# Graph transformer in one kernel: the adjacency built from bf16 one-hots, the weight in three bf16 parts, and a counts buffer that lies target by chunk

## The chip, the cores and the metric

One core of a Trainium2 chip runs the whole computation as one program. The metric is the device time in microseconds (us) from start to end. The engines are PE (TensorE, matmuls; PEld its weight loads), DVE (VectorE), ACT (ScalarE), POOL (GpSimd) and SP (SyncE, which here only starts transfers).

## The reference

Two layers of a graph network over 3125 nodes with 256 features and 100000 edges (src, dst, weight), sorted by dst. Cut to what matters here:

```
# layer 0: weighted sum over a node's edges
act_neighbor = segment_sum((xn @ W_neighbor)[src] * edge_weight[:, None], dst)
x = x + xn @ W_self + act_neighbor + bias + mix0(xn);   x = x + experts0(layernorm(x))
# layer 1: unweighted sum, with degrees
out_deg = segment_sum(ones, src);  in_deg = segment_sum(ones, dst)
agg = segment_sum((xn * rsqrt(max(out_deg, 1)))[src], dst) * rsqrt(max(in_deg, 1))
x = x + elu(agg @ weight + bias) + mix1(xn);            x = x + experts1(layernorm(x))
```

## The kernel before

Nodes lie in NB = 25 blocks (chunks) of B = 125. For each block b of targets the kernel holds a dense adjacency: 125 sources by 25 source chunks by 125 targets. The sum over edges is then 25 matmuls that accumulate (`bank<-xg,w_adj`).

**Slots.** Ahead of layer 0 each target's edges are laid into SL = 64 slots, in three fields: source chunk, row in the chunk, weight. `make_slots` on DVE splits the weight into three bf16 parts that add up exactly; `turn_slots` on PE turns the fields (the three parts add up in one column range of `ps_agg`), `keep_slots` on ACT evicts 192 fp32 columns to the DRAM tensor `slots`. POOL loads a block of it back (`slots_in`).

**Adjacency of a block.** Two targets share a slot: 64 partitions of one and 64 of the other, HW = 2 * NB = 50 columns. DVE's `onehots` makes, for a group k of GJ = 16 slots (GR = 4 groups a block), `row_hot` (128 partitions, 16 x 125, is the source row equal to the column's number?), the second half of `col_hot` (16 x 50, is the chunk equal?) and its first half (16 x 50, the second half times the weight), all in fp32. PE's `adjacency(k, q)` multiplies four slots (QJ = 4) at a time: row_hot is stationary, col_hot's 100 columns move. An fp32 matmul is two instructions in the trace, so four slots are 8. ACT's `keep_adjacency` evicts the weighted half to `adj` (`w_adj<-bank`, fp32) and the unweighted half, the counts, to `count_cur` (`count_a<-bank` and `w_qc<-bank`, bf16, two buffers in turn). Both are written with a step of 128 elements between neighbours.

**Counts.** `keep_counts` stores a block's counts to DRAM for layer 1, and DVE's `out_degrees` sums them over the targets (L1521). In layer 1 POOL loads them back and casts them to fp32 (`adjacency_in`, L587), `w_adj<-count_a` and `w_adj<-w_qc`.

**The order of the work.** There is no scheduler: each engine runs its own list in the order of the code, and they meet at semaphores. PE's `aggregate(b)` builds block b + 1 (16 times `adjacency`) between the 25 matmuls of block b, and then waits for the tail's one-hots of b (`tails`: edges that the slots do not cover, one tile at least). Pairs of buffers hold row_hot and col_hot (`hot_full`, `hot_free`) and the PSUM banks (`adj_ps_full`, `adj_ps_free`). DVE's list for a block is: the second half (k = 2, 3) of b + 1, `out_degrees(b)`, `tails(b)`, the first half (k = 0, 1) of b + 2. Block 0 is built alone (`first_adjacency`), the next nine in a plain loop. The other fifteen are built in four steps of `layer0`, four blocks a step, mixed with the projection, the norm, the hidden layer and the gates of 625 nodes. There ACT's root for the norm stands in its list behind the eviction of the first half of a block (`agg(1, LO)`, then `root`), and so does the exponential of the gates (`agg(3, LO)`, then `exp`). Layer 1 has six plain blocks (NQ) and then four blocks a step.

Of the kernel before, what the change touches and what calls it, by code (L numbers as in the profile page):

```python
# [90 lines left out]
def program(nc, a, out):  # L91
    ctx = ExitStack()
    with ctx:
# [30 lines left out]
        slots = nc.dram_tensor("slots", (NB * 128, 3 * SL), F32).ap()  # L124
# [31 lines left out]
        row_hot = sb("row_hot", [128, 2, GJ, B])  # L156
# [38 lines left out]
        count_cur = [t[0:B, :].bitcast(BF16).rearrange("p (c d) -> p c d", c=NB) for t in (count_a, w_qc)]  # L195
# [18 lines left out]
        def cut(at, n, parts=B):  # L214
            return arena[0:parts, at:at + n]
# [300 lines left out]
        def _(pool):  # L516
# [65 lines left out]
            def adjacency_in(b):  # L582
# [4 lines left out]
                pool.tensor_copy(adj[b % 2], count_cur[b % 2]).then_inc(counts_copied, 1)  # L587
# [118 lines left out]
        def _(pe):  # L706
# [48 lines left out]
            def adjacency(k, q):  # L755
# [336 lines left out]
        def _(act):  # L1092
# [33 lines left out]
            def keep_adjacency(par, groups=ALL, new=False):  # L1126
# [5 lines left out]
                for k in groups:  # L1132
                    for q in range(GJ // QJ):
# [3 lines left out]
                        act.activation(wide(adj[par], g), ps[:, :, 0, :, :], ACT.Copy)  # L1137
                        last = act.activation(wide(count_cur[par], g), ps[:, :, 1, :, :], ACT.Copy)  # L1138
# [24 lines left out]
            def keep_slots(groups):  # L1163

                for g in groups:
                    for i in range(G):
# [4 lines left out]
                        chain(act.activation(slot_out[n % 2], ps_agg[:, 0:3 * SL], ACT.Copy))  # L1171
# [185 lines left out]
        def _(dve):  # L1357
# [136 lines left out]
            def onehots(half, par, groups):  # L1494
# [3 lines left out]
                for k in groups:  # L1498
# [5 lines left out]
                    src = [cur[:, n, j0:j0 + GJ].unsqueeze(2) for n in range(3)]  # L1504
                    tt(row_hot[:, k % 2, :, :], iota_all[:, :].unsqueeze(1).to_broadcast([128, GJ, B]),  # L1505
# [575 lines left out]
```

## Time and profile before

| | |
|---|---|
| three runs | 3417.4 us median, 3412.79 to 3418.47 |
| the profiled execution | 3412.11 us; its span is 3410.5 us |
| busy share of the span | PE 73%, PEld 58%, DVE 34%, ACT 32%, POOL 17% |
| mean granted clock of PE | 0.838 |

The span is from the first to the last instruction; the 1.6 us around it are the execution's start and end. A busy share is a mean over stages with different limits: where the kernel builds adjacency (about 454 to 1531 us) it says little about who waits for whom. A granted clock of 0.50 is PE's 1.2 GHz level, 1.00 the 2.4 GHz level.

### The profile page before, as it was taken

How to read it: one execution, taken by the hardware profiler on the slowest of the kernel's cores; microseconds unless marked ns; L12 is line 12 of the kernel's file. 1: busy time of each engine (PE TensorE's matmuls, PEld its weight loads, DVE VectorE, ACT ScalarE, POOL GpSimd, SP SyncE). 2: the span in 40 equal slices, each digit the busy share in tenths (PEclk: the TensorE clock that was granted, in tenths of full speed). 3: DMA queues.
4: the chain of work that ended last, by engine and by line, in shares of the span. 5: the costliest groups of instructions: out<-in, count | busy, mean ns of one | idle time of the engine just before them, and what ended most of it. 6: DMA issues, size and time to landing. Idle time of an engine off the chain costs nothing.

```text
span 3410.5 us, 39172 instructions
## 1 busy us (share of the span) xinstructions
PE 2484.1 (73%) x11905; PEld 1986.4 (58%) x11906; DVE 1166.1 (34%) x2489; ACT 1083.1 (32%) x1985; POOL 587.4 (17%) x482
## 2 busy tenths in 40 slices
PE   0455579987967869787489926588787877853887
PEld 0223368876756757666378814366565655642776
DVE  3233357765253544532100043202333233221111
ACT  2312157775544445542133321001111111111222
POOL 1222001010010010102112100131212121212544
PEclk9777669999879789897689968798788878776999
DMA  3222011111011010112322132321212112023443
GB/s 109 72 91 80 34 41 41 40 47 39 27 43 37 24 56 28 42 37 82 94 77 74 53 116 100 88 65 33 70 42 73 51 52 62 25 73 87 82 93 63
DMA packets 168994, 208.46 MB, mean 61 GB/s; under 512 B 59830, under 2 KB 137399, under 8 KB 168860
## 3 DMA queue, kind: packets, MB, share of 16 engines
q0 software_dynamic: 75168, 89.11, 11.3%
q1 hardware_dynamic: 80342, 88.80, 8.1%
q10 hardware_dynamic: 13350, 28.87, 2.4%
q8 instruction: 71, 1.16, 0.1%
q14 instruction: 63, 0.52, 0.0%
HBM read 114.91 MB, written 93.74 MB: 61 GB/s over the span
## 4 chain that ended last, share of the span: by engine, by line
PE 57%; DMA 15%; another core or an unknown queue 14%; DVE 4%; SPq 3%; ACT 3%; issue 3%; ACTq 0%; DVEq 0%; POOL 0%; POOLq 0%
PE bank L708 53%; DMA agg_rows<-agg_t 8%; PE bank L714 4%; DMA arena<-agg_rows 3%; DMA counts<-count_a 1%; SPq L478 1%; ACT t L1099 1%; SPq L395 1%; SPq L471 1%; DMA rows_b<-arena 0%; SPq L476 0%; DMA out_rows<-arena,ids_cur 0%; DVE arena L1824 0%; DMA w_qc<-counts 0%
## 5 line engine op out<-in xcount | busy, mean ns | idle before, releaser
L708 PE MATMUL bank<-xg,w_adj 125*125 125x256 f32 (+1 forms) x2500 | 664.6, 405 | 10.7 <-POOLq L71 10.7
L708 PE MATMUL bank<-arena,row_hot 128*125 128x100 f32 x3200 | 448.8, 289 | 115.3 <-remote 70.9
L708 PEld LDWEIGHTS bank<-arena,row_hot 128*125 128x125 f32 x3200 | 443.5, 206 | 152.0 <-issue 130.5
L708 PEld LDWEIGHTS bank<-xg,w_adj 125*125 125x125 f32 x2500 | 463.8, 198 | 77.0 <-issue 11.9
L714 PE MATMUL bank<-ident,arena 125*128 125x125 f32 x700 | 158.4, 351 | 409.2 <-remote 307.0
L714 PEld LDWEIGHTS bank<-ident,arena 125*128 125x128 f32 x700 | 95.8, 174 | 469.3 <-issue 464.6
L708 PE MATMUL bank<-t,w_h 128*128 128x250 f32 (+1 forms) x1184 | 329.6, 432 | 16.2 <-remote 10.6
L1137 ACT ACTIVATE w_adj<-bank 125x200 f32<-125x200 f32 x400 | 213.3, 533 | 334.7 <-PE bank L708 324.8
L1505 DVE TENSOR_TENSOR row_hot<-iota_all,arena 128x2000 f32<-128x2000 f32 x100 | 223.9, 2239 | 270.2 <-PE bank L708 263.9
L708 PEld LDWEIGHTS bank<-t,w_h 128*128 128x128 f32 x1184 | 232.4, 202 | 110.4 <-issue 58.7
L708 PE MATMUL bank<-w_adj,arena 128*125 128x256 f32 x1024 | 241.8, 394 | 0.0
L1138 ACT ACTIVATE count_a<-bank 125x200 bf16<-125x200 f32 x208 | 227.6, 1094 | 5.6 <-issue 5.6
L708 PEld LDWEIGHTS bank<-w_adj,arena 128*125 128x125 f32 x1024 | 197.6, 197 | 30.5
L1138 ACT ACTIVATE w_qc<-bank 125x200 bf16<-125x200 f32 x192 | 210.0, 1094 | 0.0
L1099 ACT ACTIVATE t<-bank 128x250 f32<-128x250 f32 (+1 forms) x225 | 90.9, 404 | 245.0 <-PE bank L714 237.9
L637 POOL DMA_INDIRECT out_rows<-arena,ids_cur x60 | 119.8, 1996 | 150.1 <-DVEq L1791 126.7
L655 POOL DMA_INDIRECT sorted_in<-arena,pos_cur x75 | 89.4, 1191 | 229.0 <-DVEq L1747 188.7
L1118 ACT ACTIVATE arena<-bank,b_col 128x375 f32<-128x375 f32 (+1 forms) x160 | 83.0, 522 | 118.0 <-PE bank L708 118.0
L608 POOL DMA_INDIRECT xg<-feat,edge_tail x50 | 72.4, 1448 | 276.5 <-DMA edge_tail<-in_edges 234.5
L1158 ACT ACTIVATE agg_t<-bank 125x256 f32<-125x256 f32 (+1 forms) x50 | 19.1, 383 | 315.5 <-DMA agg_rows<-agg_t 282.3
L575 POOL DMA_DIRECT2D arena<-slots x25 | 14.6, 586 | 580.7 <-DVEq L1515 412.0
L1789 DVE TENSOR_TENSOR arena<-bank,be 125x256 f32<-125x256 f32 x94 | 39.9, 425 | 213.1 <-PE bank L708 212.9
(312 smaller groups left out, 2989.7 us busy)
## 6 DMA issues: line engine op xcount, KB each, us to landing
sorted_in<-pad_rows POOLq DMA_DIRECT2D x16, 878.4 KB, 16.8
arena<-sorted_in SPq DMA_DIRECT2D x49, 251.0 KB
counts<-count_a ACTq DMA_DIRECT2D x13, 781.2 KB
count_a<-counts POOLq DMA_DIRECT2D x13, 781.2 KB, 7.7
counts<-w_qc ACTq DMA_DIRECT2D x12, 781.2 KB
w_qc<-counts POOLq DMA_DIRECT2D x12, 781.2 KB, 6.1
arena<-rows_b SPq DMA_DIRECT2D x5, 1875.0 KB
w_adj<-in_L_ffn_Wd POOLq DMA_DIRECT2D x8, 1024.0 KB
```

The lines of the kernel that those rows point to most:

```text
L395: sp.dma_start(x_big[:, 5 * i:5 * i + 5, :], xv[:, 5 * i:5 * i + 5, :]).then_inc(l_x, 16)
L608: pool.indirect_dma_start(xg[:, NB, 0:D], None, feat, bass.IndirectOffsetOnAxis(ap=idx_tail[:, 0:1], axis=0)).then_inc(tail_full, 16)
L637: pool.indirect_dma_start(out, rows_of, y_out[:, i, :], None, bounds_check=N - 1, oob_is_err=False, compute_op=ALU.add).then_inc(y_landed[ ...
L655: pool.indirect_dma_start(sorted_in, bass.IndirectOffsetOnAxis(ap=pos_cur[:, k, i:i + 1], axis=0), src[:, i, :], None).then_inc(scattered, 16)
L708: return pe.matmul(o, w, r, start=first, stop=last, skip_group_check=not check)
L714: return pe.transpose(ps[:, at:at + n], src, ident[0:n, 0:n])
L1099: chain(act.activation(t4[:, 0:n, B * i:B * i + B], ps_t[i % 2][:, 0:n * B].rearrange("p (k n) -> p k n", k=n), ACT.Copy))
L1118: last = act.activation(ht[:, slot + j, lo:hi], ps_h[half][:, 0:hi - lo], func, bias=b(j))
L1137: act.activation(wide(adj[par], g), ps[:, :, 0, :, :], ACT.Copy)
L1138: last = act.activation(wide(count_cur[par], g), ps[:, :, 1, :, :], ACT.Copy)
L1505: tt(row_hot[:, k % 2, :, :], iota_all[:, :].unsqueeze(1).to_broadcast([128, GJ, B]), src[1].to_broadcast([128, GJ, B]), ALU.is_equal)
L1789: chain(tt(y_out[:, i, :], ps_y[i][0:B, 0:D], be[:, e % 2, :], ALU.add))
```

## The change

The one-hots become bf16. `row_hot` gets 128 columns in place of 125 and compares with `iota_b`; the unweighted half of `col_hot` compares with `col_nb`; both are bf16. The weight stays in its three parts: the slots hold five bf16 fields, and DVE multiplies the unweighted one-hot with each part (one operation, three times the elements). PE multiplies a slot by three matmuls with the same stationary operand: 100 columns (unweighted and first part), then 50 and 50, which add the second and third part in PSUM. A bf16 matmul is one instruction in the trace. The counts' buffer is laid target by chunk, so that ACT writes 25 neighbouring elements, and DVE's sum and POOL's cast read with a step of 25.

```diff
-        slots = nc.dram_tensor("slots", (NB * 128, 3 * SL), F32).ap()
+        slots = nc.dram_tensor("slots", (NB * 128, 5 * SL), BF16).ap()
-        row_hot = sb("row_hot", [128, 2, GJ, B])
+        row_hot = sb("row_hot", [128, 2, GJ, 128], BF16)
+        iota_b, col_nb = sb("iota_b", [128, 128], BF16), sb("col_nb", [128, HW], BF16)
-        count_cur = [t[0:B, :].bitcast(BF16).rearrange("p (c d) -> p c d", c=NB) for t in (count_a, w_qc)]
+        count_cur = [t[0:B, :].bitcast(BF16).rearrange("p (d c) -> p d c", c=NB) for t in (count_a, w_qc)]
...
-                pool.tensor_copy(adj[b % 2], count_cur[b % 2]).then_inc(counts_copied, 1)
+                pool.tensor_copy(adj[b % 2], count_cur[b % 2].rearrange("p d c -> p c d")).then_inc(counts_copied, 1)
...
-                    last = mm(ps_adj[q % 2][0:B, 2 * HW * i:2 * HW * i + 2 * HW], x[:, QJ * q + i, :], y[:, QJ * q + i, :],
-                              True, True)
+                    o, j = ps_adj[q % 2][:, 2 * HW * i:2 * HW * i + 2 * HW], QJ * q + i
+                    mm(o, x[:, j, :], y[:, j, 0:2, :], True, False, False)
+                    mm(o[:, HW:], x[:, j, :], y[:, j, 2, :], False, False, False)
+                    last = mm(o[:, HW:], x[:, j, :], y[:, j, 3, :], False, True, False)
...
-                            o = ps_agg[:, SL * min(n, 2):SL * min(n, 2) + SL]
+                            o = ps_agg[:, SL * n:SL * n + SL]
...
-                        act.activation(wide(adj[par], g), ps[:, :, 0, :, :], ACT.Copy)
-                        last = act.activation(wide(count_cur[par], g), ps[:, :, 1, :, :], ACT.Copy)
+                        act.activation(wide(adj[par], g), ps[:, :, 1, :, :], ACT.Copy)
+                        kept = count_cur[par].rearrange("p (h j) c -> p j h c", h=2)[:, QJ * g:QJ * g + QJ, :, :]
+                        last = act.activation(kept, ps[:, :, 0, :, :], ACT.Copy)
...
-                        chain(act.activation(slot_out[n % 2], ps_agg[:, 0:3 * SL], ACT.Copy))
+                        chain(act.activation(slot_out[n % 2], ps_agg[:, 0:5 * SL], ACT.Copy))
...
-                    src = [cur[:, n, j0:j0 + GJ].unsqueeze(2) for n in range(3)]
-                    tt(row_hot[:, k % 2, :, :], iota_all[:, :].unsqueeze(1).to_broadcast([128, GJ, B]),
-                       src[1].to_broadcast([128, GJ, B]), ALU.is_equal)
-                    chain(tt(col_hot[k % 2][:, :, HW:], col_no[:, :].unsqueeze(1).to_broadcast([128, GJ, HW]),
+                    src = [cur[:, n, j0:j0 + GJ].unsqueeze(2) for n in range(2)]
+                    parts = cur[:, 2:5, j0:j0 + GJ].rearrange("p a j -> p j a").unsqueeze(3)
+                    y = col_hot[k % 2]
+                    tt(row_hot[:, k % 2, :, :], iota_b[:, :].unsqueeze(1).to_broadcast([128, GJ, 128]),
+                       src[1].to_broadcast([128, GJ, 128]), ALU.is_equal)
+                    chain(tt(y[:, :, 0, :], col_nb[:, :].unsqueeze(1).to_broadcast([128, GJ, HW]),
                              src[0].to_broadcast([128, GJ, HW]), ALU.is_equal))
-                    last = tt(col_hot[k % 2][:, :, 0:HW], col_hot[k % 2][:, :, HW:], src[2].to_broadcast([128, GJ, HW]), ALU.mult)
+                    last = tt(y[:, :, 1:4, :], y[:, :, 0:1, :].to_broadcast([128, GJ, 3, HW]),
+                              parts.to_broadcast([128, GJ, 3, HW]), ALU.mult)
```

No instruction changes its place. On PE, in `aggregate` of the first block, the list reads before (`arena` is col_hot, L71 a wait):

```order
L708 MATMUL bank<-arena,row_hot 125x100 x4
L708 MATMUL bank<-xg,w_adj 125x256
L71 ISA
L708 MATMUL bank<-arena,row_hot 125x100 x4
L708 MATMUL bank<-xg,w_adj 125x256 x2
L71 ISA
```

and now, for the same four slots and the chunks behind them:

```order
L710 MATMUL bank<-arena,row_hot 128x100
L710 MATMUL bank<-arena,row_hot 128x50 x2
L710 MATMUL bank<-arena,row_hot 128x100
L710 MATMUL bank<-arena,row_hot 128x50 x2
L710 MATMUL bank<-arena,row_hot 128x100
L710 MATMUL bank<-arena,row_hot 128x50 x2
L710 MATMUL bank<-arena,row_hot 128x100
L710 MATMUL bank<-arena,row_hot 128x50 x2
L710 MATMUL bank<-xg,w_adj 125x256 x2
L71 ISA
```

Four matmuls of the code have become twelve between the same waits. On DVE, at the second half of a block, the list reads before:

```order
L1505 TENSOR_TENSOR row_hot<-iota_all,arena 128x2000
L1507 TENSOR_TENSOR arena<-col_no,arena 128x16x50
L1509 TENSOR_TENSOR arena<-arena 128x16x50
L87 ISA
L71 ISA
L1521 TENSOR_REDUCE arena<-count_a 125x25
```

and now:

```order
L1512 TENSOR_TENSOR row_hot<-iota_b,arena 128x2048
L1514 TENSOR_TENSOR arena<-col_nb,arena 128x16x50
L1516 TENSOR_TENSOR arena<-arena 128x16x150
L87 ISA
L71 ISA
L1529 TENSOR_REDUCE arena<-count_a 125x25
```

The operations are as many as before; two of the three have more elements, and all operands have 16 bits.

## Rows read from the trace of the kernel before

**Rows 1.** The page, part 1: busy time of each engine.

```profile
PE 2484.1 (73%) x11905; PEld 1986.4 (58%) x11906; DVE 1166.1 (34%) x2489; ACT 1083.1 (32%) x1985; POOL 587.4 (17%) x482
```

**Rows 2.** Windows: the stretch, busy time by engine, granted clock, DMA share.

```profile
core 0: us, PE busy (x) PEld busy (x) DVE busy (x) ACT busy (x) POOL busy (x), PEclk, DMA share, GB/s
518.00:752.00 234.00, 223.57 (x1504) 199.79 (x1504) 175.15 (x209) 180.42 (x273) 26.79 (x25) 0.99 0.12 40
752.00:972.00 220.00, 176.48 (x991) 149.74 (x991) 102.88 (x156) 109.06 (x169) 10.04 (x12) 0.86 0.11 37
```

**Rows 3.** Groups by form on DVE: busy us, mean ns of one, idle before.

```profile
L1505 DVE TENSOR_TENSOR row_hot<-iota_all,arena 128x2000 f32<-128x2000 f32 x100 | 223.9, 2239 | 270.2 <-PE bank L708 263.9 <-issue 3.4 <-remote 2.9
L1509 DVE TENSOR_TENSOR arena<-arena 128x800 f32<-128x800 f32 x100 | 99.3, 993 | 3.5
L1507 DVE TENSOR_TENSOR arena<-col_no,arena 128x800 f32<-128x800 f32 x100 | 98.4, 984 | 0.0
L1521 DVE TENSOR_REDUCE arena<-count_a 125x3200 bf16 x10 | 34.9, 3486 | 5.7 <-remote 5.7
L1911 DVE TENSOR_REDUCE inv_out<-arena 125x25 f32<-125x1250 f32 x1 | 2.5, 2464 | 0.2 <-DVE pos_cur L1746 0.2
L1597 DVE CAST arena<-w_adj 125x320 bf16<-125x320 f32 x5 | 1.8, 358 | 0.2
```

**Rows 4.** Timeline of DVE over one block of the plain loop.

```profile
719.07 2.23 DVE L1505 TENSOR_TENSOR row_hot<-iota_all,arena 128x2000 f32<-128x2000 f32 x1
...
729.63 2.24 DVE L1505 TENSOR_TENSOR row_hot<-iota_all,arena 128x2000 f32<-128x2000 f32 x1 [2.32 <-PE bank L708]
...
736.44 2.24 DVE L1505 TENSOR_TENSOR row_hot<-iota_all,arena 128x2000 f32<-128x2000 f32 x1 [2.63 <-PE bank L708]
...
748.06 2.23 DVE L1505 TENSOR_TENSOR row_hot<-iota_all,arena 128x2000 f32<-128x2000 f32 x1
```

**Rows 5.** Groups by form on ACT and POOL.

```profile
L1138 ACT ACTIVATE count_a<-bank 125x200 bf16<-125x200 f32 x208 | 227.6, 1094 | 5.6 <-issue 5.6
L1137 ACT ACTIVATE w_adj<-bank 125x200 f32<-125x200 f32 x400 | 213.3, 533 | 334.7 <-PE bank L708 324.8 <-remote 9.0
L1099 ACT ACTIVATE t<-bank 128x250 f32<-128x250 f32 x200 | 76.2, 381 | 198.4 <-PE bank L714 192.2 <-remote 3.2 <-issue 1.4
L587 POOL CAST w_adj<-w_qc 125x3200 f32<-125x3200 bf16 x12 | 34.2, 2852 | 308.4 <-PE bank L708 301.9 <-DMA w_qc<-counts 6.5
L1171 ACT ACTIVATE arena<-bank 128x192 f32<-128x192 f32 x25 | 8.3, 332 | 79.4 <-PE bank L708 74.5 <-DMA slots<-arena 5.0
```

**Rows 6.** Timeline of PE: slots turned (bf16), and four slots multiplied (fp32).

```profile
337.72 0.71 PE L708 MATMUL bank<-ident_b,arena 125*128 125x64 bf16 x10 [7.24 <-remote]
...
497.63 1.01 PE L708 MATMUL bank<-arena,row_hot 128*125 128x100 f32 x8
```

**Rows 7.** Timeline of one mixed block, all engines.

```profile
826.87 1.28 ACT L1107 ACT_TABLE_LOAD   x1
...
828.51 0.19 DVE L1398 RECIPROCAL rs<-sd 125x5 f32<-125x5 f32 x1 [12.18 <-ACT sd L1107]
...
835.22 2.00 PE L708 MATMUL bank<-arena,row_hot 128*125 128x100 f32 x8 [9.14 <-remote]
...
846.48 2.23 DVE L1505 TENSOR_TENSOR row_hot<-iota_all,arena 128x2000 f32<-128x2000 f32 x1
...
851.44 0.29 PE L708 MATMUL bank<-col_tail,row_tail 125*125 125x25 f32 x2
```

**Rows 8.** Windows of the first adjacency, and behind that idle stretch.

```profile
466.00:486.00 20.00, 19.99 (x90) 18.72 (x90) 12.41 (x9) 15.19 (x23) 2.43 (x3) 0.50 0.03 9
...
835.00:839.00 4.00, 3.78 (x14) 3.40 (x15) 3.97 (x3) 1.42 (x2) 0.00 (x0) 0.50 0.00 0
```

**Rows 9.** Timeline of layer 1's plain blocks: PE at two tails.

```profile
2208.59 1.22 PE L708 MATMUL bank<-xg,oh_tail 125*125 125x257 f32 x2 [14.84 <-DMA xg<-feat,edge_tail]
...
2239.86 1.22 PE L708 MATMUL bank<-xg,oh_tail 125*125 125x257 f32 x2 [1.93 <-DMA xg<-feat,edge_tail]
```

More of the change, by code:

```diff
@@ L237, in program @@
         slot_f = [cut(10245 + G * SL * i, G * SL).rearrange("p (i k) -> p i k", i=G) for i in range(4)]
-        slot_out = [cut(11530 + 192 * i, 192, 128) for i in range(2)]
-        slot_cur = [cut(8965 + 192 * i, 192, 128).rearrange("p (a j) -> p a j", j=SL) for i in range(2)]
-        col_hot = [cut(2560 + 1600 * k, 1600, 128).rearrange("p (j n) -> p j n", j=GJ) for k in range(2)]
+        slot_out = [cut(11530 + 160 * i, 160, 128).bitcast(BF16) for i in range(2)]
+        slot_cur = [cut(8965 + 160 * i, 160, 128).bitcast(BF16).rearrange("p (a j) -> p a j", j=SL) for i in range(2)]
+        col_hot = [cut(2560 + 1600 * k, 1600, 128).bitcast(BF16).rearrange("p (j a n) -> p j a n", j=GJ, a=4) for k in range(2)]
         deg_all = cut(17800, NB * HW).rearrange("p (b n) -> p b n", b=NB)
@@ L538, in _ @@
             chain(pool.tensor_copy(ident_b[:, :], ident[:, :]))
+            pool.iota(iota_b[:, :], [[1, 128]], base=0, channel_multiplier=0, allow_small_or_imprecise_dtypes=True)
             chain.restart()
@@ L821, in turn_slots @@
                         for n in range(5):
-                            o = ps_agg[:, SL * min(n, 2):SL * min(n, 2) + SL]
-                            mm(o, slot_src[:, i, n, SL:3 * SL], ident_b[0:B, 0:SL], n < 3, False)
-                            last = mm(o, slot_src[:, i, n, 0:2 * SL], ident_b[0:B, SL:2 * SL], False, n in (0, 1, 4))
+                            o = ps_agg[:, SL * n:SL * n + SL]
+                            mm(o, slot_src[:, i, n, SL:3 * SL], ident_b[0:B, 0:SL], True, False)
+                            last = mm(o, slot_src[:, i, n, 0:2 * SL], ident_b[0:B, SL:2 * SL], False, True)
                         last.then_inc(agg_full, 1)
@@ L1520, in out_degrees @@
                 take(dve, count_full[par])
-                chain(dve.tensor_reduce(deg_all[:, ds(b, 1), NB:].rearrange("p b n -> p (b n)"), count_cur[par], AX.X, ALU.add))
+                chain(dve.tensor_reduce(deg_all[:, ds(b, 1), NB:].rearrange("p b n -> p (b n)"), count_cur[par].rearrange("p d c -> p c d"), AX.X, ALU.add))
                 dve.sem_inc(count_used[par], 1)
@@ L1613, in dense_or_tails @@
                 chain(ts(col_no[:, :], col_no[:, :], 1.0, flag[:, 0:1], ALU.add, ALU.mult))
-                chain(ts(col_no[:, :], col_no[:, :], -1.0, None, ALU.add))
+                chain(ts(col_nb[:, :], col_no[:, :], -1.0, None, ALU.add))
                 chain(ts(n_f[:, :], n_f[:, :], -1.0, flag[0:1, 1:2], ALU.add, ALU.mult))
```

## The prediction

> **What bounds the kernel now.** I read the page first: PE is busy for 73% of the span [rows 1], so a cheaper matmul is worth something only where PE sets the pace. The busy times by stretch say where that is. From 518 to 752 us the plain loop of layer 0 makes eight blocks in 234 us, 29.25 us each, with PE busy for 223.6, ACT for 180.4 and DVE for 175.2 at a clock of 0.99; a step of the mixed part (752 to 972) has PE busy for 176.5 of 220 and DVE for 102.9 [rows 2]. So PE bounds the plain loop, and DVE is some 20% behind it. That margin is what the change spends.
>
> I then laid one block of DVE out in order of time [rows 4]. From one k = 0 one-hot (719.07) to the next (748.06) there are 28.99 us, with two waits on PE of 2.32 and 2.63. DVE's own work, chain waits and the tail's small operations included, is therefore 24.04 us a block. The reader should hold these two numbers side by side: 29.25 is the period, and 24.04 is what the period falls to if DVE alone sets it.
>
> **The one-hots on DVE.** A k group was 2000, 800 and 800 elements in 2239, 984 and 993 ns [rows 3]. The first and the last give 1246 ns for 1200 elements, 1.04 ns each, and 0.16 us fixed. Now they are 2048, 800 and 2400 elements (16 slots x 3 parts x 50). No row has a two-input operation with 16-bit operands on DVE, so this is a price between bounds. At the same 1.04 ns: 2.29, 0.98 and 2.65, that is +1.71 a group and +6.8 a block. The nearest row that runs faster than one element a cycle is a cast to bf16, 320 elements in 358 ns, (358 - 163) / 320 = 0.61 ns [rows 3]: at that rate the three take 1.41, 0.65 and 1.63, which is -0.5 a group. I take the first: it is the same operation with the same operand of inner step 0 (a slot's value spread over 128, 50 or 50 columns), the cast has no such operand.
>
> The Trainium skill speaks to this twice, and against the change. "VectorE: DVE Perf Modes", The perf-mode tier table, lets a two-input operation on bf16 run at twice the fp32 rate. "Vector Engine (DVE) Microarchitecture Reference", section 5.1, adds that a two-source operation whose one operand reads a single element again and again ran at 1x on trn2. By the second the sum is the one below; by the first alone the kernel would end near the rival's time or under it. No run here shows either yet.
>
> **The reduction over counts.** Its 3200 bf16 took 3486 ns in a row. Now the sum over d reads with a step of 25 elements, 50 bytes. The nearest row is the sum over deg_all, which steps by 25 words: 1250 elements in 2464 ns [rows 3], (2464 - 163) / 1250 = 1.84 ns. So 3200 x 1.84 + 163 = 6.05 us, +2.6 a block. The low end is no loss (3.49); the high end, by an ACT row in which 2-byte elements at wide steps cost (1094 - 172) / 200 = 4.6 ns [rows 5], would be absurd for a read, and I stop at 8 us.
>
> **Plain loop.** 24.04 + 6.84 + 2.57 = 33.45 us of DVE a block, against 29.25 now: eight times +4.2 = **+34**. PE falls behind that bound: its four slots took 1.01 us for 8 matmuls [rows 6]; they are now 12 with one pass each. Ten bf16 matmuls of 64 columns took 0.71 with all latency [rows 6], so 12 cost at most 0.85, and I take 0.5. PE's block shrinks by 16 x 0.5 = 8 us and is hidden whole.
>
> **ACT.** The counts copy cost 1094 ns for 200 elements, where 200 fp32 at a wide step took 533 and 250 in a row 381 [rows 5]. (That row and the slots' 192 in 332 give ACT 0.84 ns an element and 0.17 us fixed.) With 25 neighbours in a run I take 0.5 us; the bounds are 0.34 and 1.09. In the plain loop ACT is hidden either way.
>
> **First adjacency.** Nothing but one-hots and their matmuls runs here, with PE busy for 19.99 of 20 us over 90 matmuls at a granted 0.50, the 1.2 GHz level [rows 8], 33 matmuls a group, so 7.3 us. DVE now sets it with some 5.8 a group: 4 x -1.5 and a first group that comes 1.7 later: **-5**.
>
> **Mixed part.** Fifteen blocks are built beside the node steps. One is shown [rows 7]: ACT reaches the root at 826.87, only when it has evicted the first half, DVE gets it at 828.51 after 12.18 of waiting, makes the second half, sums, and has the tail's one-hots ready at 846.48; PE takes them at 851.44. The first half shrinks by 8 x 0.5 = 4.0, DVE's stretch grows by 2 x 1.71 + 2.57 = 6.0, so the tail is ready at 848.5: -2.9. The fourth block of a step has the same shape (-2.7), the third has no such wait (-1.2). In the first, DVE's two later groups are ahead of PE's node work, and it gains some 0.5. That is -7.3 a step, about -26 for 15. Against it stand new idle stretches of PE of 3 to 5 us before the turning, the hidden layer and the gates. After 9.14 us of idle the granted clock was 0.50 for the next 4 us [rows 7, 8]; I put +4 a step on that. Sum: **-10**.
>
> **Layer 1.** POOL's cast of 3200 counts (2.85 us, [rows 5]) now reads with the same 50-byte step; with DVE's 0.8 ns more an element it takes 5.4. Of the plain blocks of layer 1, the first, the third and the fifth wait for POOL's chain (14.84 and 1.93 us in the first and third, [rows 9]), so the cast's growth lands there three times: **+8**. Bounds 0 and +12. The Trainium skill, "GPSIMD Engine Reference", section Performance pitfalls for Q7 kernels, gives 2.9 cycles for 1.9 at steps over 8 bytes; by that the cast would take 4.3 us, an estimate, and the term would be +4. No trace here has such a read on POOL.
>
> **Slots.** 320 columns for 192 in the eviction (332 ns; 250 take 381, so 0.84 ns each) [rows 5]: 25 x 0.11 = **+3**, since PE waits for ACT between the slots.
>
> Sum: +34 - 5 - 10 + 8 + 3 = +30 on the profiled execution's 3412.1, 3442. The median of the runs is 5 higher (3417.4), so I forecast 3446.
>
> **Rivals.** A difference under 0.2% (7 us) is not told from no change here.
>
> *The two-byte operations run faster than one element a cycle.* For it speaks the cast; against it the operand of step 0. A block then costs DVE 24.04 - 2.1 + 2.6 = 24.5, the plain loop gains 8 x 4.7 = 38 in place of losing 34, and each of 15 mixed blocks is 2 x 2.2 better: -66 more. 3446 - 72 - 66 = 3308. Chance 0.10.
>
> *The reduction is not slowed, so that the kernel is faster.* Its place is the DVE stretch between the last one-hot and the tail in every block. Each us less is worth 23 us (8 plain and 15 mixed blocks). At 3.49 us the sum is 30 - 23 x 2.57 = -29, 3388; it turns at 6.05 - 30 / 23 = 4.7 us. For it speaks only that a 2-byte element may fare better than a word; against it the deg_all row. Chance 0.15.
>
> *PE and ACT give nothing back.* If the counts copy stays at 1.09 and the 12 matmuls cost 0.85, the first halves in the mixed part shrink by 1 us and not 4, and PE's clock stays low longer in the loop: +25 to +45 more, 3480. Chance 0.12.
>
> *The terms cancel* within 7 us of 3417: chance 0.10. The forecast itself, 3425 to 3465, has 0.53. Faster by more than 0.2%: 0.10 + 0.15, and 0.02 from the edge: 0.27; same 0.10; slower 0.63. The range leaves out the first rival and the top of the third: 3380 to 3490.
>
> **What the changed profile would show.** Right: the second multiply near 2.65 us and the first compare near 2.29; the reduction near 6; DVE without waits on PE in the plain loop, a period near 33.5, PE there with idle before each k group and busy under 75%. The counts copy near 0.5; the four slots' 12 matmuls near 0.5; the cast near 5.4. Wrong: a multiply of 1.3 to 1.7, or a reduction under 4.7, or a plain loop that is under 29 us a block. If DVE is priced right and PE still has no idle time there, its clock has stayed at the lower level, which I did not count.

## The result, and the profile after

| | before | changed |
|---|---|---|
| median of the runs | 3415.1 us (4 runs) | 3478.7 us (4 runs, 3459.2 to 3481.3) |
| ratio | | 1.0176, 95% interval 1.0136 to 1.0217 |
| profiled execution, its span | 3410.5 us | 3477.3 us |

The kernel is slower by 1.8%, some 60 us. The page's busy times, against [rows 1]:

```profile
PE 2366.6 (68%) x13505; PEld 1807.2 (52%) x13506; DVE 1420.8 (41%) x2489; ACT 807.6 (23%) x1985; POOL 679.8 (20%) x483
```

The windows of the plain loop, the first mixed step and the first adjacency, against [rows 2, 8]:

```profile
518.00:752.00 234.00, 168.75 (x1763) 129.91 (x1763) 213.85 (x182) 80.05 (x236) 19.13 (x20) 0.82 0.10 34
752.00:972.00 220.00, 164.31 (x1343) 125.67 (x1343) 141.84 (x145) 70.28 (x186) 15.77 (x14) 0.79 0.10 34
...
466.00:486.00 20.00, 10.31 (x163) 9.47 (x164) 19.45 (x11) 8.16 (x24) 2.05 (x3) 0.50 0.08 26
```

In the plain loop PE went from 223.6 us busy of 234 to 168.8, and DVE from 175.2 to 213.9: DVE is the bound now, and PE's granted clock fell from 0.99 to 0.82. The operations by form, against [rows 3, 5]:

```profile
L1516 DVE TENSOR_TENSOR arena<-arena 128x2400 bf16<-128x2400 bf16 x100 | 265.9, 2659 | 3.5
L1512 DVE TENSOR_TENSOR row_hot<-iota_b,arena 128x2048 bf16<-128x2048 bf16 x100 | 228.6, 2286 | 101.7 <-PE bank L710 97.8 <-remote 3.9
L1514 DVE TENSOR_TENSOR arena<-col_nb,arena 128x800 bf16<-128x800 bf16 x100 | 98.6, 986 | 0.0
L1529 DVE TENSOR_REDUCE arena<-count_a 125x3200 bf16 x10 | 57.6, 5759 | 5.7 <-remote 5.7
...
L1143 ACT ACTIVATE count_a<-bank 125x200 bf16<-125x200 f32 x208 | 78.4, 377 | 6.2 <-issue 6.2
L1176 ACT ACTIVATE arena<-bank 128x320 bf16<-128x320 f32 x25 | 10.9, 437 | 78.9 <-PE bank L710 74.4 <-DMA slots<-arena 4.4
L589 POOL CAST w_adj<-w_qc 125x3200 f32<-125x3200 bf16 x12 | 69.1, 5761 | 294.0 <-PE bank L710 291.5 <-DMA w_qc<-counts 2.6
```

The timeline of DVE in the plain loop, against [rows 4]:

```profile
721.27 2.29 DVE L1512 TENSOR_TENSOR row_hot<-iota_b,arena 128x2048 bf16<-128x2048 bf16 x1
723.47 0.98 DVE L1514 TENSOR_TENSOR arena<-col_nb,arena 128x800 bf16<-128x800 bf16 x1
724.49 2.66 DVE L1516 TENSOR_TENSOR arena<-arena 128x2400 bf16<-128x2400 bf16 x1
727.53 2.29 DVE L1512 TENSOR_TENSOR row_hot<-iota_b,arena 128x2048 bf16<-128x2048 bf16 x1 [0.38 <-PE bank L710]
```

The timeline of PE in the same block, against [rows 6]:

```profile
715.82 0.61 PE L710 MATMUL bank<-col_tail,row_tail 125*125 125x25 f32 x2 [5.00 <-DVE oh_tail L1559]
...
721.62 1.51 PE L710 MATMUL bank<-arena,row_hot 128*128 128x100 bf16 x24 [2.46 <-remote]
...
728.29 0.56 PE L710 MATMUL bank<-arena,row_hot 128*128 128x100 bf16 x12
```

DVE's waits of 2.32 and 2.63 us have gone but for 0.38; PE now waits 5.00 for the tail and 2.46 for the first group. Its four slots (12 matmuls) take 0.56 us at 728.29, where the granted clock is 1.00 (728.2 to 731), and 0.75 right behind the wait (24 in 1.51), where it is 0.50 (721.6 to 726).

Where the 66.8 us between the two profiled executions lie is read from DVE's 25 sums over counts and POOL's 25 casts, one of each a block (start times, us; worked out from the timelines):

```
                                  before    changed   difference gained on the way
sum of block 0                    506.99     502.71      -4.3
sum of block 8  (plain loop)      741.18     773.87     +37.0
sum of block 24 (mixed part)     1586.06    1614.12      -4.6
first cast (rest of layer 0)     2176.79    2206.47      +1.6
25th cast (layer 1)              2945.10    3004.75     +30.0
end                              3410.5     3477.3       +7.1
```

Of the last line 2.9 us are the 25th cast itself, which the change made that much longer. The rest is not explained: from the start of the 25th cast to the end the eleven kernels below took 463 to 471 us, the one before 465.4 and the changed one 472.5.

### The profile page after: what moved, and what is told of

Read it like the earlier page. It is cut to its first block, busy times and chain, and to the rows that moved or that the text cites. A ratio compares the mean times of both kernels' runs of the same rounds, so it can differ in the third digit from the quotient of the medians.

```text
span 3477.3 us, 42373 instructions
## 1 busy us (share of the span) xinstructions
PE 2366.6 (68%) x13505; PEld 1807.2 (52%) x13506; DVE 1420.8 (41%) x2489; ACT 807.6 (23%) x1985; POOL 679.8 (20%) x483
## 4 chain that ended last, share of the span: by engine, by line
PE 45%; DMA 17%; another core or an unknown queue 13%; DVE 12%; issue 4%; SPq 3%; ACT 3%; DVEq 1%; POOL 0%; ACTq 0%; POOLq 0%
PE bank L710 41%; DMA agg_rows<-agg_t 10%; PE bank L716 4%; DMA arena<-agg_rows 3%; DVE arena L1529 2%; DVE row_hot L1512 2%; DVE arena L1516 2%; DMA out_rows<-arena,ids_cur 1%; DVE arena L1514 1%; SPq L479 1%; ACT t L1103 1%; DVE sd L2002 1%; SPq L396 1%; SPq L472 1%
## 5 line engine op out<-in xcount | busy, mean ns | idle before, releaser
L710 PE MATMUL bank<-xg,w_adj 125*125 125x256 f32 (+1 forms) x2500 | 694.8, 417 | 13.5 <-POOLq L71 13.5
L716 PE MATMUL bank<-ident,arena 125*128 125x125 f32 x700 | 166.2, 365 | 428.7 <-remote 331.3
L710 PEld LDWEIGHTS bank<-arena,row_hot 128*128 128x128 bf16 x4800 | 229.0, 104 | 231.1 <-issue 189.8
L710 PE MATMUL bank<-arena,row_hot 128*128 128x50 bf16 (+1 forms) x4800 | 242.7, 203 | 152.3 <-remote 136.2
L1512 DVE TENSOR_TENSOR row_hot<-iota_b,arena 128x2048 bf16<-128x2048 bf16 x100 | 228.6, 2286 | 101.7 <-PE bank L710 97.8
L1516 DVE TENSOR_TENSOR arena<-arena 128x2400 bf16<-128x2400 bf16 x100 | 265.9, 2659 | 3.5
L657 POOL DMA_INDIRECT sorted_in<-arena,pos_cur x75 | 102.3, 1364 | 259.8 <-DVEq L1755 219.6
L589 POOL CAST w_adj<-w_qc 125x3200 f32<-125x3200 bf16 x12 | 69.1, 5761 | 294.0 <-PE bank L710 291.5
L610 POOL DMA_INDIRECT xg<-feat,edge_tail x50 | 80.8, 1616 | 193.0 <-DMA edge_tail<-in_edges 142.7
L710 PE MATMUL bank<-t,w_adj 128*128 128x250 f32 x480 | 108.2, 379 | 1.0 <-ACTq L1194 1.0
```

What stands on the lines that cost most here:

```text
L589: pool.tensor_copy(adj[b % 2], count_cur[b % 2].rearrange("p d c -> p c d")).then_inc(counts_copied, 1)
L610: pool.indirect_dma_start(xg[:, NB, 0:D], None, feat, bass.IndirectOffsetOnAxis(ap=idx_tail[:, 0:1], axis=0)).then_inc(tail_full, 16)
L657: pool.indirect_dma_start(sorted_in, bass.IndirectOffsetOnAxis(ap=pos_cur[:, k, i:i + 1], axis=0), src[:, i, :], None).then_inc(scattered, 16)
L710: return pe.matmul(o, w, r, start=first, stop=last, skip_group_check=not check)
L716: return pe.transpose(ps[:, at:at + n], src, ident[0:n, 0:n])
L1512: tt(row_hot[:, k % 2, :, :], iota_b[:, :].unsqueeze(1).to_broadcast([128, GJ, 128]), src[1].to_broadcast([128, GJ, 128]), ALU.is_equal)
```

## The experiments

Each of the eleven further kernels ran in five rounds beside the kernel before; the ratios are to that. They ran on three occasions, on which the kernel before took 3416.9, 3416.4 (the kernels with the early sum, and "pairs, counts as before") and 3409.4 us ("cast in a row" and the last two), so small differences are to be read from the ratios and not from the medians. The stages are given as in the table above: a plain block is an eighth of the way from sum 0 to sum 8, "mixed" is from sum 8 to sum 24, "layer 1" from the first cast to the 25th.

| kernel | median, us | ratio (95%) | plain block | mixed | layer 1 |
|---|---|---|---|---|---|
| before | 3415.1 | | 29.3 | 844.9 | 768.3 |
| changed | 3478.7 | 1.0176 (1.0136 to 1.0217) | 33.9 | 840.3 | 798.3 |
| one-hots alone | 3397.4 | 0.9939 (0.9925 to 0.9953) | 30.7 | 820.2 | 765.2 |
| counts alone | 3451.6 | 1.0097 (1.0083 to 1.0112) | 32.9 | 837.7 | 795.0 |
| cast in five | 3468.2 | 1.0156 (1.0141 to 1.0170) | 33.9 | 839.2 | 792.1 |
| cast in a row | 3438.2 | 1.0085 (1.0062 to 1.0108) | 33.9 | 839.1 | 765.2 |
| rows packed | 3446.3 | 1.0088 (1.0074 to 1.0102) | 32.4 | 830.0 | 798.6 |
| counts alone, early sum | 3428.8 | 1.0038 (1.0026 to 1.0050) | 28.2 | | 794.6 |
| changed, early sum | 3433.0 | 1.0050 (1.0036 to 1.0065) | 33.1 | | 798.3 |
| pairs, counts as before | 3279.6 | 0.9601 (0.9587 to 0.9615) | 25.0 | 749.2 | 765.2 |
| the same, early sum | 3273.7 | 0.9585 (0.9569 to 0.9602) | 23.6 | | 765.2 |
| pairs, early sum, new counts, cast in five | 3269.2 | 0.9592 (0.9567 to 0.9618) | 22.9 | | 795.9 |
| pairs, early sum, new counts, cast in a row | 3240.9 | 0.9507 (0.9483 to 0.9530) | 23.0 | | 766.6 |

With the early sum, the last sum keeps its place and the others move, so the mixed stretch isn't comparable there and stands empty.

### The two halves of the change, each alone

**One-hots alone** puts the counts' buffer back:

```diff
-        count_cur = [... "p (d c) -> p d c", c=NB) ...]
+        count_cur = [... "p (c d) -> p c d", c=NB) ...]
...
-                pool.tensor_copy(adj[b % 2], count_cur[b % 2].rearrange("p d c -> p c d"))
+                pool.tensor_copy(adj[b % 2], count_cur[b % 2])
...
-                        last = act.activation(kept, ps[:, :, 0, :, :], ACT.Copy)
+                        last = act.activation(wide(count_cur[par], g), ps[:, :, 0, :, :], ACT.Copy)
...
```

DVE's sum over counts gets the old order with it.

> The bf16 one-hots stay, the counts' buffer lies chunk by target again. If the terms add up as single operations: the sum over counts is 3.49 us again and the cast of layer 1 is 2.85, the counts copy 1.09. The plain loop's block falls from 34.0 to 31.7 us (-18 for eight), the mixed part by up to 2.3 us a block less what the slower counts copy takes (-10 to -34), layer 1 by 35: in all 3390 to 3420. Rival: layer 1's loss does not come from the cast but from the clock; then the DVE operations of some 5.3 and 3.8 us stay long there, and the kernel ends at 3425 to 3450.

3397.4 us: the first theory, the single operations add up. The sum took 3486 ns again, the cast 2850, the counts copy 1094, and layer 1 fell to 765.2. The kernel with this half alone is faster than the one before: the slower plain loop (30.7) is more than paid by the mixed part (-25).

**Counts alone** is the kernel before with only the buffer turned (the same lines the other way).

> The kernel before with fp32 one-hots, only the counts' buffer target by chunk. If DVE's extra 2.3 us a block are covered by PE in the plain loop, its block stays at 29.2 us; the mixed part moves by -10 to +34 (sum over counts longer, counts copy shorter), layer 1 by +35 from the cast: 3440 to 3485. Rival: layer 1's loss has another source and the layout costs nothing there: 3405 to 3430.

3451.6 us, inside the range, but for a reason that the expectation denied. The plain block was to stay at 29.2 because PE covered the sum; it went to 32.9, by more than the sum's own 2.3 us. The timeline of DVE in this kernel shows it waiting, and that of PE behind it, what PE waits for:

```profile
692.42 5.76 DVE L1521 TENSOR_REDUCE arena<-count_a 125x3200 bf16 x1 [0.57 <-remote]
701.57 2.23 DVE L1505 TENSOR_TENSOR row_hot<-iota_all,arena 128x2000 f32<-128x2000 f32 x1
...
712.97 2.24 DVE L1505 TENSOR_TENSOR row_hot<-iota_all,arena 128x2000 f32<-128x2000 f32 x1 [3.16 <-PE bank L708]
719.78 2.24 DVE L1505 TENSOR_TENSOR row_hot<-iota_all,arena 128x2000 f32<-128x2000 f32 x1 [2.64 <-PE bank L708]
```

```profile
704.00 0.29 PE L708 MATMUL bank<-zero_r,zero_w 1*128 1x285 bf16 x1 [0.95 <-ACTq L1159]
706.05 3.38 PE L708 MATMUL bank<-arena,row_hot 128*125 128x100 f32 x16 [1.76 <-remote]
```

Windows of the same kernel (the granted clock is the third number from the end):

```profile
700.00:706.00 6.00, 3.21 (x17) 1.90 (x16) 5.83 (x14) 1.16 (x4) 0.56 (x1) 1.00 0.19 68
706.00:710.00 4.00, 3.95 (x19) 3.83 (x20) 3.77 (x3) 1.14 (x4) 0.00 (x0) 0.57 0.32 113
```

DVE still waits for PE twice a block (5.8 us in all), and PE nevertheless waits 1.76 us for DVE: the sum stands in DVE's list between the fourth one-hot group and the first group of the next block, and there PE and DVE meet with almost no margin. In the kernel before PE took that group with no wait for DVE:

```profile
722.24 0.99 DVE L1509 TENSOR_TENSOR arena<-arena 128x800 f32<-128x800 f32 x1
723.48 0.29 PE L708 MATMUL bank<-zero_r,zero_w 1*128 1x285 bf16 x1 [1.05 <-ACTq L1159]
723.73 1.98 PE L708 MATMUL bank<-arena,row_hot 128*125 128x100 f32 x16
```

DVE had finished the group at 723.23 and PE took it at 723.73: 0.5 us to spare, against a sum that is now 2.3 us longer.

Then the clock doubles the loss: behind the wait the granted clock was 0.57 for 4 us (the windows above), nearly the 1.2 GHz level, and the 16 matmuls took 3.38 us for 1.98. 1.76 and 1.40 are 3.2 of the 3.6 us a block.

Beside this loss stands a gain that nobody forecast. In the first adjacency (466 to 486 us) the granted clock was 1.00 in this kernel and 0.50 in the one before, and the first sum came at 494.62 us instead of 506.99. No run here shows why the clock rose earlier.

### The place of the sum

The sum over a block's counts goes behind the first half of the next block's one-hots, where DVE waits for PE:

```diff
                 onehots(half, par, HI)
-                out_degrees(b, 1 - par)
...
                     onehots(q + (j + 2) // 2, j % 2, LO)
+                    out_degrees(q * 2 + j + 1, (j + 1) % 2)
```

> The fp32 one-hots with the counts' buffer target by chunk, and DVE sums the counts of a block earlier: behind the first half of the next block's one-hots, where it waits for PE, and no more between the fourth one-hot group and the tail. Theory: in the kernel before, PE and DVE meet at the tail and the first one-hots of the next block with almost no time to spare (0.3 us), so the 2.3 us of a longer sum went to PE's path and lowered its clock (32.9 us a block). With the sum moved it costs nothing: block 29.2 us, 29 us less in the plain loop, some 3420 or, with the mixed blocks' gain, down to 3390. Rival: the sum loads a DVE that has no room anyway; the block stays at 32 to 33 us and the kernel within 10 us of 3452.

> The changed kernel with the sum over counts moved in the same way. Theory: in the plain loop DVE works without a pause, so the place of the sum changes nothing there (33.5 to 34.0 us a block); in the mixed blocks the sum goes from a stretch that PE waits for into one where DVE waits, up to 5.8 us for 15 blocks, less what it delays the node work: 3400 to 3455. Rival: the sum's place is off the path in the mixed blocks too, 3470 to 3485.

With fp32 one-hots the same 5.7 us of sum, moved, cost nothing: the block went from 32.9 to 28.2 us, even under the 29.3 of the kernel before. (Whether this last us comes from the counts copy, 0.38 us instead of 1.09, or from the sum's new place was not tried apart: there is no run of the kernel before with an early sum.) That shows that the place, not DVE's load, cost the time. The kernel as a whole took 3428.8 us, above the 3390 to 3420 that was expected, though well under the rival's. In the changed kernel the plain block went from 33.9 only to 33.1, as DVE has no pause to put the sum in; the first cast of layer 1 came at 2166.1 instead of 2206.5, so that some 33 of the 40 us come from outside the plain loop. At 3433.0 us the kernel is inside the range of its theory.

### The cast in layer 1

```diff
-                pool.tensor_copy(adj[b % 2], count_cur[b % 2].rearrange("p d c -> p c d")).then_inc(counts_copied, 1)
+                for c in range(0, NB, 5):
+                    last = pool.tensor_copy(adj[b % 2][:, c:c + 5, :], count_cur[b % 2].rearrange("p d c -> p c d")[:, c:c + 5, :])
+                last.then_inc(counts_copied, 1)
```

> The changed kernel, with layer 1's cast in five pieces of five chunks. Theory: a DVE operation that starts during POOL's cast is held until that one POOL instruction ends; with pieces of 1.2 us the held ones fall from 5.3, 3.8 and 2.7 us to 1 to 2, some 6 us a step, 20 to 25 in all: about 3455. Rival: POOL and DVE only share a rate while both run, or POOL keeps what it holds from piece to piece; then DVE's operations stay as long as the whole cast and the kernel is at 3470 to 3490.

```diff
-                pool.tensor_copy(adj[b % 2], count_cur[b % 2].rearrange("p d c -> p c d")).then_inc(counts_copied, 1)
+                pool.tensor_copy(flat(adj[b % 2]), flat(count_cur[b % 2])).then_inc(counts_copied, 1)
```

> The changed kernel, but POOL casts the counts of layer 1 in the buffer's own order (3200 in a row), so that layer 1 sums over wrongly ordered adjacency; everything else as changed. Theory: the whole growth of layer 1 (30 us from the first cast to the last) is the strided cast, by POOL's own list, by the gather behind it and by the DVE operations that it holds; the cast is 2.85 us again and the kernel at 3440 to 3455. Rival: layer 1's growth has a second source (the clock, the order of transfers), and it stays above 3465.

The cast in a row leaves out the reordering, so layer 1 sums there over an adjacency in the wrong order; only its time is of use. It took 3438.2 us, just under its range. Layer 1 is at 765.2: all of its 30 us hang on that one instruction. How, shows a stretch of POOL and DVE, first in the kernel before, then in the changed one, then with five pieces:

```profile
2394.39 2.89 POOL L587 CAST w_adj<-count_a 125x3200 f32<-125x3200 bf16 x1 [16.09 <-PE bank L708]
2394.90 2.40 DVE L1994 TENSOR_SCALAR sd<-arena 125x5 f32<-125x5 f32 x1 [0.34 <-DMA arena<-agg_rows]
```

```profile
2431.57 5.74 POOL L589 CAST w_adj<-count_a 125x3200 f32<-125x3200 bf16 x1 [11.62 <-PE bank L710]
2432.09 5.26 DVE L2002 TENSOR_SCALAR sd<-arena 125x5 f32<-125x5 f32 x1 [0.34 <-DMA arena<-agg_rows]
...
2485.86 5.77 POOL L589 CAST w_adj<-w_qc 125x3200 f32<-125x3200 bf16 x1 [34.33 <-PE bank L710]
2487.93 3.77 DVE L1752 TENSOR_TENSOR lt<-lt,lg 125x40 f32<-125x40 f32 x1
...
2494.24 0.65 PE L716 MATMUL bank<-ident,arena 125*128 125x125 f32 x4 [1.70 <-remote]
```

```profile
2428.09 6.43 POOL L590 CAST w_adj<-count_a 125x640 f32<-125x640 bf16 x5 [9.92 <-PE bank L712]
2428.60 0.83 DVE L2004 TENSOR_SCALAR sd<-arena 125x5 f32<-125x5 f32 x1 [0.34 <-DMA arena<-agg_rows]
...
2430.18 4.75 DVE L2008 TENSOR_SCALAR arena<-arena,rs 125x256 f32<-125x256 f32 x5
```

Five elements a partition took DVE 5.26 us. It started inside the cast and ended at 2437.35, the cast at 2437.31; in the kernel before 2397.30 and 2397.28. This DVE operation is held until POOL's instruction ends, however few its elements. (The Trainium skill, "SBUF — State Buffer", Who interferes with whom: DVE and GpSimd share a pair of ports, and an instruction that takes the pair has it until it ends, while the other engine's is blocked. The trace agrees: 5.26 us for an operation that takes 0.17 us in the last kernel of the table, where it starts just ahead of the cast.) Not every DVE operation is held. Those with one input from a PSUM bank kept their time inside the cast (`lg<-bank,cnt` 0.20 us, `arena<-bank,arena` 0.42), and so did the reciprocal `rs<-sd`. In the last kernel of the table it runs inside a cast that started at 2225.09:

```profile
2224.57 0.17 DVE L2006 TENSOR_SCALAR sd<-arena 125x5 f32<-125x5 f32 x1 [0.34 <-DMA arena<-agg_rows]
2225.26 0.19 DVE L2008 RECIPROCAL rs<-sd 125x5 f32<-125x5 f32 x1 [0.52 <-ACT sd L1112]
```

In pieces the hold of the first operation is 0.83 us, but POOL casts again after each piece, and the next DVE operations, five in 4.75 us for 1.41 in the kernel before, are held in turn.

The medians differ by 10 us and not by the 20 to 25 expected, and the intervals of the two ratios overlap: 10 us are not told from nothing here. The profiles show less. From the ninth cast on (four mixed steps) layer 1 took 634.8 us before, 655.5 changed, 649.6 in pieces: 6 of these 21 us came back. So the hold is real, but pieces are no remedy for it. One wait of PE that comes once a step shows why, here in the three kernels, before, changed and in pieces:

```profile
2401.95 1.21 PE L708 MATMUL bank<-xg,oh_tail 125*125 125x257 f32 x2 [7.79 <-DVE oh_tail L1554]
...
2441.98 1.21 PE L710 MATMUL bank<-xg,oh_tail 125*125 125x257 f32 x2 [10.63 <-DVE oh_tail L1562]
...
2437.41 1.21 PE L712 MATMUL bank<-xg,oh_tail 125*125 125x257 f32 x2 [9.54 <-DVE oh_tail L1564]
```

PE waits for the tail's one-hots, which DVE makes behind the held operations. The wait grew by 2.84 us; the held operations (5.26 and 1.41 us for 2.40 and 1.41) grew by 2.86. In pieces they are 0.83 and 4.75, 1.09 less than in one, and the wait is 1.09 less. The second hold of a step is `lt<-lt,lg` (3.77 us for 0.84), behind which PE waits 1.70 us where it did not wait at all in the kernel before. Windows of the 62 matmuls behind it, in the same order (the third number from the end is the granted clock):

```profile
2454.56:2469.77 15.21, 12.03 (x62) 9.09 (x63) 5.00 (x24) 2.29 (x6) 10.76 (x9) 1.00 0.25 66
...
2496.66:2513.01 16.35, 13.78 (x62) 10.67 (x63) 5.03 (x24) 2.29 (x6) 10.73 (x9) 0.84 0.26 66
...
2492.14:2509.99 17.85, 15.70 (x62) 12.23 (x63) 5.12 (x24) 2.29 (x6) 10.74 (x10) 0.73 0.30 76
```

The same work took 1.1 us more at a granted clock of 0.84. In pieces PE's wait was shorter (1.02 us), but the granted clock behind it was 0.73 and the stretch 2.6 us longer than before; why the shorter wait had the lower clock is open. 2.8, 1.7 and 1.1 us are 5.6, and the mixed steps grew by 5.2 each: DVE's held operations and the clock behind them account for the mixed steps. POOL's own list, 2.9 us longer at each cast, is what the plain blocks pay for: PE's waits for POOL's gather there went from 1.93 to 5.20 and from 2.78 to 5.67 us.

### What the 16-bit compare needs

```diff
-        row_hot = sb("row_hot", [128, 2, GJ, 128], BF16)
+        row_hot, iota_rep = sb("row_hot", [128, 2, 128, GJ], BF16), sb("iota_rep", [128, 128, GJ], BF16)
...
-                    tt(row_hot[:, k % 2, :, :], iota_b[:, :].unsqueeze(1).to_broadcast([128, GJ, 128]),
-                       src[1].to_broadcast([128, GJ, 128]), ALU.is_equal)
+                    tt(row_hot[:, k % 2, :, :], iota_rep[:, :, :],
+                       cur[:, 1, j0:j0 + GJ].unsqueeze(1).to_broadcast([128, 128, GJ]), ALU.is_equal)
```

> The changed kernel with row_hot laid column by slot (16 slots innermost) and compared with a full table of column numbers, so that all three operands step by one element. Theory: it was the operand of inner step 0 that kept the 16-bit compare at one element a cycle; it falls from 2.29 us to 1.2 to 1.4, the plain block from 34.0 to about 30, the mixed blocks by 2: about 3415. Rival: a two-input operation takes one element a cycle in any layout; 2.29 stays and the kernel is within 7 us of 3479. Against both: PE's weight load now reads with a step of 32 bytes; if it is slower than 0.1 us, four slots take over 0.55 us.

Three groups of this kernel, DVE and PE:

```profile
L1513 DVE TENSOR_TENSOR row_hot<-iota_rep,arena 128x2048 bf16<-128x2048 bf16 x100 | 122.1, 1221 | 171.4 <-PE bank L711 168.5 <-remote 2.9
L711 PEld LDWEIGHTS bank<-arena,row_hot 128*128 128x128 bf16 x4800 | 359.4, 161 | 179.0 <-issue 146.1
L711 PE MATMUL bank<-arena,row_hot 128*128 128x50 bf16 x3200 | 331.3, 217 | 0.0
```

The compare fell from 2286 to 1221 ns, from 1.04 to 0.52 ns an element ((2286 - 163) / 2048 and (1221 - 163) / 2048): it was the operand of inner step 0 that had kept it at the slower rate. Half of the expected gain did not come: 3446 us, not 3415. PE's weight load, now with a step of 32 bytes, took 161 ns for 104, four slots some 0.9 us for 0.56, and DVE waited for PE again (1.93 and 1.66 us in one block).

So both layouts are wanted at once: slots' values in pairs, one-hots in the old order. The slots' eviction writes each value twice, and every operand of the one-hots ends in two neighbours:

```diff
-                        chain(act.activation(slot_out[n % 2], ps_agg[:, 0:5 * SL], ACT.Copy))
+                        chain(act.activation(slot_out[n % 2].rearrange("p (n t) -> p n t", t=2),
+                                             ps_agg[:, 0:5 * SL].unsqueeze(2).to_broadcast([128, 5 * SL, 2]), ACT.Copy))
...
+                    src = [cur[:, n, j0:j0 + GJ, :].unsqueeze(2) for n in range(5)]
+                    tt(row_hot[:, k % 2, :, :].rearrange("p j (m t) -> p j m t", t=2),
+                       iota_b[:, :].rearrange("p (m t) -> p m t", t=2).unsqueeze(1).to_broadcast([128, GJ, 64, 2]),
+                       src[1].to_broadcast([128, GJ, 64, 2]), ALU.is_equal)
...
+                    for n in range(3):
+                        last = tt(y[:, :, 1 + n, :, :], y[:, :, 0, :, :], src[2 + n].to_broadcast([128, GJ, NB, 2]), ALU.mult)
```

> The bf16 one-hots with the counts chunk by target, every slot field stored twice in neighbouring columns, so that each operand of the one-hots ends in a pair of step 1, and row_hot and col_hot keep their layout for PE (the multiply is three operations of 800). Theory: the 16-bit speed needs a pair in a row, not a whole row: the compare of rows falls from 2.29 to 1.2 us, of columns from 0.99 to 0.6, the multiplies from 2.66 to 1.8 in three, 2.3 us a group; the plain block goes from 30.7 to where PE sets it, 24 to 26 us, the kernel from 3397 to 3310 to 3350. Rival: the pair is too short a row; the times stay at 2.29, 0.99 and three of 0.99, and the kernel is at 3400 to 3415.

> The same with pairs and with the sum over counts moved behind the first half of the next block's one-hots. Theory: both gains add in the mixed blocks, where DVE's stretch behind the root shrinks by 3.5 us more: 3270 to 3330. Rival: with fast one-hots PE or ACT (1.1 us for the counts of four slots beside 0.5 for the weighted ones, 25.7 us a block) sets the pace, and the move gives under 7 us beyond the kernel with pairs alone.

Groups of the first of the two:

```profile
L1516 DVE TENSOR_TENSOR arena<-arena 128x800 bf16<-128x800 bf16 x300 | 154.6, 571 | 3.4
L1510 DVE TENSOR_TENSOR row_hot<-iota_b,arena 128x2048 bf16<-128x2048 bf16 x100 | 122.2, 1222 | 240.4 <-PE bank L710 237.4 <-remote 2.9
L1513 DVE TENSOR_TENSOR arena<-col_nb,arena 128x800 bf16<-128x800 bf16 x100 | 57.0, 570 | 0.0
L710 PEld LDWEIGHTS bank<-arena,row_hot 128*128 128x128 bf16 x4800 | 218.2, 103 | 214.0 <-issue 183.5
```

A pair is enough, and PE keeps its 103 ns. The kernel took 3279.6 us, under the range expected: beside "one-hots alone", from which it differs by the pairs only, a plain block gained 5.8 us and the mixed part 71. The early sum adds 6 us, which the two intervals don't tell from nothing: 3273.7 us is in the range of the theory, but so small a step is what the rival said. ACT is busy for 164 of 200 us there (windows of that kernel from 540 to 740 us):

```profile
540.00:740.00 200.00, 171.53 (x1943) 131.97 (x1941) 144.41 (x269) 164.21 (x266) 20.95 (x25) 0.94 0.16 52
```

```profile
540.00:740.00 200.00, 169.94 (x1897) 132.90 (x1893) 159.04 (x266) 88.30 (x257) 21.88 (x24) 0.96 0.16 53
```

The second window is the same stretch of the faster of the last two kernels: with pairs and the early sum, the counts' layout of the change is worth having, if layer 1 doesn't pay for it. One leaves the adjacency of layer 1 in the buffer's order and lets PE step through it:

```diff
-                pool.tensor_copy(adj[b % 2], count_cur[b % 2].rearrange("p d c -> p c d")).then_inc(counts_copied, 1)
+                pool.tensor_copy(flat(adj[b % 2]), flat(count_cur[b % 2])).then_inc(counts_copied, 1)
...
-                            mm(ps_agg[0:B, 0:cols], adj[par][:, c, 0:B], xg[:, c, 0:cols], False, False, False)
+                            near = flat(adj[par]).rearrange("p (d c) -> p c d", c=NB) if layer else adj[par]
+                            mm(ps_agg[0:B, 0:cols], near[:, c, 0:B], xg[:, c, 0:cols], False, False, False)
```

> Pairs, the early sum, and the counts target by chunk; layer 1's adjacency keeps that order, so POOL's cast reads and writes in a row, and PE takes its stationary operand with a step of 25 words. Theory: ACT, busy 82% of the plain loop with pairs, is freed by the 0.38 us counts copy; the sum of 5.7 us lies where DVE waits; 10 to 40 us under the 3274 of pairs with the early sum. Rival: the weight load with a step of 100 bytes costs PE more than 0.2 us a matmul in layer 1 (625 of them, two passes each); then 3290 or more.

> The same, but the adjacency of layer 1 in its old order, with the strided cast in five pieces. Layer 1 then loses 20 to 30 us by the cast, as the split kernel did beside the one before; the adjacency stage gains as in the kernel above: 3255 to 3300. If ACT was not what held the adjacency stage, it ends at 3290 to 3305.

3240.9 us, 4.9% under the kernel before and 0.8% of it under pairs with the early sum alone; both kernels are in their ranges. With the cast in pieces (3269.2 us) the gain of the adjacency stage is eaten up by layer 1: its ratio, 0.9592, is not told from the 0.9585 without the new counts. PE's step of 100 bytes cost little: layer 1's weight loads went from 200 to 328 ns, but they overlap the matmuls, which went from 401 to 416 ns in the mean, and layer 1 took 766.6 us for 765.2.

## Why the prediction was right, and where its steps were off

It forecast 3446 us with a range of 3380 to 3490; the kernel took 3478.7. The sign and the range hold, and the plain loop lost by the mechanism forecast. The size was off: the two profiled executions differ by 67 us for the 30 of the sum. The time lies above the 3425 to 3465 that the forecast gave itself, and inside the range only because that was widened for a rival whose reason did not come true. That part is luck. (3412.1 and 30, and the median 5.3 higher, give 3447, not 3446.)

- **The one-hots on DVE.** Right: 2.29, 0.99 and 2.66 us for 2.29, 0.98 and 2.65. The reason given, the operand of inner step 0, was shown by the packed rows and the pairs. The Trainium skill, "Vector Engine (DVE) Microarchitecture Reference", section 5.1, has a two-source operation that reads one element again and again at 1x. The traces agree with it and not with the perf-mode tier table of "VectorE: DVE Perf Modes" taken alone, which has twice the fp32 rate for bf16: 2286 ns with such an operand, 1222 without.
- **The reduction.** 5.75 us for 6.05, from a row whose elements were twice as wide. Right within its bounds.
- **Plain loop.** +37 for +34, a period of 33.9 us for 33.5, and PE idle as said. But the picture beside it, a margin of 29.25 against 24.04, was wrong: it would let the fp32 kernel take 5 us more of DVE for nothing. Counts alone took it 3.6 us a block. What counts is the margin at the one meeting of the two lists, and there it was 0.5 us. In the changed kernel the error hid, since DVE has no pause there anyway.
- **ACT, PE, slots.** 0.38 us for 0.5, 0.56 for 0.5, +0.105 us a slot eviction for 0.11. Right.
- **First adjacency.** -5 and +3 for the slots, -2; measured up to the first sum -4.3.
- **Mixed part.** -10, measured -4.6. The two halves alone gave -24.7 and -7.2 there, so the gains don't add. A reading of this, not tried by itself: in the fp32 kernel the first half of a block ran at the pace of ACT's and PE's four slots, and either relief shortens it; with bf16 a group of one-hots takes DVE 5.9 us, and nothing else counts then. [Rows 7] and its answer in the changed kernel have DVE's wait for the root at 12.18 and 7.60 us, 4.6 less for the 4.0 forecast:

```profile
857.47 0.19 DVE L1403 RECIPROCAL rs<-sd 125x5 f32<-125x5 f32 x1 [7.60 <-ACT sd L1111]
...
865.91 0.84 PE L710 MATMUL bank<-arena,row_hot 128*128 128x100 bf16 x12 [10.15 <-remote]
...
871.99 5.77 DVE L1529 TENSOR_REDUCE arena<-count_a 125x3200 bf16 x1 [0.57 <-remote]
```

- **Layer 1.** This is the step that failed: +8, measured +30.0. The cast was priced well (5.4, measured 5.75; the 4.3 of the estimate beside it was too low), but it was counted in three plain blocks. The plain blocks gave 9.3, as forecast; the other 21 came from the four mixed steps, of which the prediction said nothing, through DVE operations held by the cast and PE's clock behind the waits. The hold was to be seen before: five elements took 2.40 us beside a cast.
- **Terms that the sum did not have.** +1.6 in the rest of layer 0 and +7.1 behind the 25th cast, of which 2.9 are the cast.
- **The rivals.** 16-bit speed did not come in the changed kernel, but comes with pairs. The sum was slowed as forecast. PE and ACT did give something back; that the total still came out at that rival's 3480 is by layer 1, not by its reason.

## What to carry to other kernels

A busy share, even of one loop, is no margin: look at the place in each engine's list where the operation stands, and take the wait that is left at the next meeting of the lists as what it may grow by. A new layout is to be priced at every reader, in late stages too, and an operation on POOL with what it holds on DVE: cutting it into pieces helped little, giving it a layout that it reads in a row helped wholly. For 16-bit two-input operations on DVE with a broadcast value, store the value twice and let each operand end in a pair: half the time, and PE keeps its layout.

## What the runs showed of the hardware

- A weight load of 128 bf16 columns took 104 ns in a row and 161 ns with a step of 32 bytes. One of 125 fp32 columns took 200 ns in a row and 328 with a step of 100 bytes, which cost layer 1 under 2 us in 625 pairs of loads.
- A small DVE operation of the kinds TENSOR_SCALAR or TENSOR_TENSOR with all inputs in SBUF that started inside a POOL cast ended within 0.1 us of the cast's end (`sd<-arena` 5.26 us for 0.17, `lt<-lt,lg` 3.77). With an input from a PSUM bank, or as a RECIPROCAL, it was not held (0.42, 0.20 and 0.19 us).
- A wait of PE of 1.76 us was followed by 4 us at a granted clock of 0.57, which nearly doubled its price; one of 1.70 us in layer 1 had 16 us at a mean of 0.84 behind it where the kernel before, without the wait, had 1.00.
- DVE's sum over bf16 with a step of 50 bytes took 1.75 ns an element ((5759 - 163) / 3200), one with 4-byte elements at 100 bytes 1.84; POOL's cast doubled, from 0.89 to 1.80 ns an element; ACT's write of 200 two-byte values took 377 ns in runs of 25 neighbours and 1094 with a wide step.
